# First products moved into the gelu blocks of a pipelined macaron layer (mixture FFN, selective scan, mixture FFN)

### What is the reference?

```python
x = x + 0.5 * ffn(layernorm(x))
x = x + ssm(layernorm(x))
x = x + 0.5 * ffn(layernorm(x))

def ffn(x):
    idx = argmax(softmax(x @ Wg + bg))
    h = gelu(einsum('th,ehi->tei', x, W1) + b1)      # first product, all experts
    y = einsum('tei,eih->teh', h, W2) + b2           # second product
    return y[idx]

def ssm(x):
    xn = rmsnorm(x) * norm_w
    x_path, z = split(xn @ in_proj_w.T)
    x_path = silu(causal_conv4(x_path) + conv_b)
    dt_x, B, C = split(x_path @ x_proj_w.T)
    dt = softplus(dt_x @ dt_proj_w.T + dt_proj_b)
    h[t] = exp(dt[t] * A) * h[t-1] + dt[t] * x_path[t] * B[t]
    y[t] = sum_n(h[t] * C[t]) + D * x_path[t]
    return (y * silu(z)) @ out_proj_w.T + x
```

### What does the change do?

The work is the same; its place in the engines' lists changes. A first product now has a place (slot, number) in TensorE's list and another one in ScalarE's. The first products of experts 0, 1 and 2 of the second FFN move to slot 15 of the iteration before, and the others stand in slots 1, 2, 3, 5 and 6. The first two of the first FFN move from slots 9 and 10 to places late in slots 8 and 9. In each gelu block one copy of PH (expert 0 of the first FFN, expert 2 of the second) stands between the two gelus. The gate of the second FFN comes behind a first product of its slot, the output projection ahead of the second product of slot 4, and its addition on VectorE and the statistics behind it one slot earlier. The sum of the last states moves from slot 1 to slot 0 of TensorE's list.

```diff
--- before.py
+++ after.py
@@ -46,8 +46,8 @@
 
 
 STAGES = [("ln_f1", 3, 0, 1, 0), ("gate_f1", 3, 1, 2, 1), ("z0", 1, 0, 2, 2), ("z1", 1, 1, 3, 2),
-          ("out", -1, 0, 4, 2), ("oh_f1", 3, 1, 5, 1), ("bc", 1, 0, 6, 0), ("dt1", 1, 1, 6, 1),
-          ("dt0", 1, 0, 7, 0), ("ln_f2", -1, 1, 9, 0), ("gate_f2", -1, 0, 10, 0), ("oh_f2", -1, 1, 12, 0),
+          ("out", -1, 0, 4, 1), ("oh_f1", 3, 1, 5, 1), ("bc", 1, 0, 6, 0), ("dt1", 1, 1, 6, 1),
+          ("dt0", 1, 0, 7, 0), ("ln_f2", -1, 1, 9, 0), ("gate_f2", -1, 0, 10, 1), ("oh_f2", -1, 1, 12, 0),
           ("ln_p", 2, 0, 13, 0), ("x1", 2, 1, 14, 0), ("x0", 2, 0, 14, 1)]
 PE_AT = {name: at for name, _, _, *at in STAGES}
 G_SEQ = [(name, bank, off) for name, off, bank, _, _ in sorted(STAGES, key=lambda stage: stage[3:])]
@@ -55,7 +55,7 @@
 
 ACT_AT = {"ln_f1": 1.5, "silu": 4.0, "bc": 6.0, "dt1": 6.5, "dt0": 7.0, "soft": 7.0, "gelu_f2": 7.5,
           "ln_f2": 9.5, "ln_p": 13.5, "taps": 14.5, "gelu_f1": 15.5}
-DVE_AT = {"gated1": 1.5, "y_f2": 1.5, "gate_f1": 3.0, "out": 5.5, "oh_f1": 6.0, "stats_f2": 6.0, "gated0": 9.5,
+DVE_AT = {"gated1": 1.5, "y_f2": 1.5, "gate_f1": 3.0, "out": 4.5, "oh_f1": 6.0, "stats_f2": 5.0, "gated0": 9.5,
           "y_f1": 10.0, "stats_p": 10.5, "gate_f2": 11.0, "stats_f1": 12.0, "oh_f2": 13.0, "tap01": 15.0, "tap2": 15.5}
 POOL_AT = {"root_f2": 6.5, "norm_f2": 7.0, "dt": 8.0, "dtx": 8.5, "root_p": 11.0, "norm_p": 12.0, "root_f1": 12.5,
            "norm_f1": 13.0}
@@ -63,10 +63,16 @@
          "c2": 14, "dt1": 15, "c3": 15}
 
 
-W1_AT = [[(s, k, 3) for s, k in ((9, 0), (10, 0), (11, 0), (12, 0), (12, 1), (13, 0), (14, 0), (15, 0))],
-         [(s, k, -2) for s, k in ((1, 0), (2, 0), (3, 0), (3, 1), (4, 0), (5, 0), (6, 0), (7, 0))]]
-W2_AT = [[(s, 2) for s in (4, 6, 8, 8, 8, 9, 9, 9)], [(s, -2) for s in (10, 11, 12, 13, 14, 14, 15, 15)]]
-W1_ORDER = sorted((s, k, w, e, off) for w in range(2) for e, (s, k, off) in enumerate(W1_AT[w]))
+
+
+W1_AT = [[(8, 2, 7, 3, 3), (9, 2, 9, 0, 3), *[(s, 0, s, 0, 3) for s in (10, 11, 12, 13, 14, 15)]],
+         [(15, 1, 15, 0, -1), (15, 2, 15, 1, -1), (15, 3, 15, 3, -1), (1, 0, 0, 0, -2), (2, 0, 2, 0, -2),
+          (3, 0, 3, 0, -2), (5, 0, 4, 2, -2), (6, 0, 6, 0, -2)]]
+
+W2_AT = [[(s, 1, 2) for s in (4, 6, 8, 8, 8, 9, 9, 9)],
+         [(s, k, -2) for s, k in ((10, 1), (11, 1), (12, 1), (13, 1), (14, 1), (14, 1), (15, 1), (15, 2))]]
+W1_ORDER = sorted((s, k, w, e, off) for w in range(2) for e, (s, k, _, _, off) in enumerate(W1_AT[w]))
+W1_TAKES = sorted((s, k, w, e, off) for w in range(2) for e, (_, _, s, k, off) in enumerate(W1_AT[w]))
 W1_PLACE = {(w, e): n for n, (_, _, w, e, _) in enumerate(W1_ORDER)}
 
 D_AT = {8: 0, 12: 1}
@@ -83,9 +89,14 @@
     return [(w, e, off) for at, k, w, e, off in W1_ORDER if (at, k) == (s, place)]
 
 
-def w2_units(s):
-
-    return [(w, e, off) for w in range(2) for e, (at, off) in enumerate(W2_AT[w]) if at == s]
+def w1_takes(s, place):
+
+    return [(w, e, off) for at, k, w, e, off in W1_TAKES if (at, k) == (s, place)]
+
+
+def w2_units(s, place):
+
+    return [(w, e, off) for w in range(2) for e, (at, k, off) in enumerate(W2_AT[w]) if (at, k) == (s, place)]
 
 
 def g_uses(i, name):
@@ -444,7 +455,7 @@
                 if not it.has(off):
                     return
                 if e == 0:
-                    made = it if w == 0 else it.before()
+                    made = it if off == LN_OFF[w] else it.before()
                     made.wait_read(pe, g_free, f"oh_f{w + 1}")
                 it.wait_unit(pe, ph_free, w, e, 0)
                 nc.tensor.matmul(PH[:, :], Lm[:, e, :], ohT[:, w, :], start=True, stop=False)
@@ -547,7 +558,7 @@
                     for unit in w1_units(s, 0):
                         first_product(it, *unit)
                     stages(it, s, 1)
-                    if s == 1 and it.has(-1):
+                    if s == 0 and it.has(-1):
                         sum_states(it, -1, 7)
                     if s % 2 == 1 and s > 1 and it.has(0):
                         sum_states(it, 0, (s - 3) // 2)
@@ -555,10 +566,11 @@
                         nc.tensor.matmul(Y[:, :], Dd[:, D_AT[s], :],
                                          xs[:, it.i0 % 2, D_AT[s]].rearrange("p b l -> p (b l)"),
                                          start=False, stop=False)
-                    for unit in w2_units(s):
-                        second_product(it, *unit)
-                    for unit in w1_units(s, 1):
-                        first_product(it, *unit)
+                    for k in (1, 2, 3):
+                        for unit in w1_units(s, k):
+                            first_product(it, *unit)
+                        for unit in w2_units(s, k):
+                            second_product(it, *unit)
                     stages(it, s, 2)
 
             schedule(body)
@@ -584,32 +596,41 @@
                 it.wait_unit(act, ph_full, w, e, 1)
                 nc.scalar.copy(hs[:, w, e, :], PH[:, :]).then_inc(ph_free, 1)
 
-            def gelus(it, w):
-
-                it.wait_unit(act, ph_free, w, E - 1, 1)
+            def take_units(it, s, k):
+                for unit in w1_takes(s, k):
+                    take_first(it, *unit)
+
+            def gelus(it, w, s, off):
+
+                if it.has(off):
+                    it.wait_unit(act, ph_free, w, E - 1, 1)
                 for k in range(2):
-                    a = hs[:, w, 4 * k:4 * (k + 1)].rearrange("p e t -> p (e t)")
-                    nc.scalar.activation(a, a, ACT.Gelu).then_inc(gelu[w], 1)
-                nc.scalar.preload_act_table_set(EXP_LN)
-
-            def decays(it, off, s):
-
-                for u in (2 * s, 2 * s + 1):
-                    h, q, m = place(s)
-                    g = 2 * m + u % 2
-                    if s % 8 == 0 and u % 2 == 0:
-                        it.wait(act, dt_in[h], off, 16, 16)
-                    last = [v for v in range(u) if v % NA == u % NA]
-                    if last:
-                        back, v = 0, last[-1]
-                    else:
-                        back, v = 1, [v for v in range(UN) if v % NA == u % NA][-1]
-                    if v // 2 in POOL_C:
-                        it.wait(act, scan, off - back, UN, v + 1)
-                    else:
-                        it.wait(act, prod, off - back, NV, on_dve(v + 1))
-                    nc.scalar.activation(dA[u % NA][:, :], dt_rep[:, h, g, :], ACT.Exp,
-                                         scale=A[:, h, g, q:q + 1]).then_inc(decay, 1)
+                    if it.has(off):
+                        a = hs[:, w, 4 * k:4 * (k + 1)].rearrange("p e t -> p (e t)")
+                        nc.scalar.activation(a, a, ACT.Gelu).then_inc(gelu[w], 1)
+                    if k == 0:
+                        take_units(it, s, 3)
+                if it.has(off):
+                    nc.scalar.preload_act_table_set(EXP_LN)
+
+            def make_decay(it, off, u):
+
+                s = u // 2
+                h, q, m = place(s)
+                g = 2 * m + u % 2
+                if s % 8 == 0 and u % 2 == 0:
+                    it.wait(act, dt_in[h], off, 16, 16)
+                last = [v for v in range(u) if v % NA == u % NA]
+                if last:
+                    back, v = 0, last[-1]
+                else:
+                    back, v = 1, [v for v in range(UN) if v % NA == u % NA][-1]
+                if v // 2 in POOL_C:
+                    it.wait(act, scan, off - back, UN, v + 1)
+                else:
+                    it.wait(act, prod, off - back, NV, on_dve(v + 1))
+                nc.scalar.activation(dA[u % NA][:, :], dt_rep[:, h, g, :], ACT.Exp,
+                                     scale=A[:, h, g, q:q + 1]).then_inc(decay, 1)
 
             def stages(it, t):
                 c = (it.i0 + 1) % 2
@@ -653,10 +674,10 @@
                     nc.scalar.activation(sp[:, :, :], sp[:, :, :], ACT.Exp, scale=-1.0).then_inc(soft, 1)
                     it.wait(act, soft, 1, 2, 1)
                     nc.scalar.activation(sp[:, :, :], sp[:, :, :], ACT.Ln, bias=1.0).then_inc(soft, 1)
-                if t == ACT_AT["gelu_f2"] and it.has(-2):
-                    gelus(it, 1)
-                if t == ACT_AT["gelu_f1"] and it.has(3):
-                    gelus(it, 0)
+                if t == ACT_AT["gelu_f2"]:
+                    gelus(it, 1, int(t), -2)
+                if t == ACT_AT["gelu_f1"]:
+                    gelus(it, 0, int(t), 3)
 
             def body(it):
                 if it.i0 == FIRST + 1:
@@ -664,13 +685,14 @@
                     nc.scalar.copy(Wxdt[:, :, :].rearrange("p k m -> p (k m)"), Y[:, :]).then_inc(combined, 1)
                 for s in range(SLOTS):
                     stages(it, s)
-                    for unit in w1_units(s, 0):
-                        take_first(it, *unit)
                     off, t = (s + LEAD_X) // SLOTS, (s + LEAD_X) % SLOTS
+                    take_units(it, s, 0)
```

(8 more changed lines are left out.)

### What does the profiler show before the change?

How to read it: one execution, slowest core, us unless ns; L and a number is a source line. 1 busy time by engine, 2 the same in 40 slices (tenths; PEclk the granted TensorE clock), 3 DMA queues, 4 the chain that set the end, 5 groups by cost and what they waited for, 6 DMA issues and landing times.

```text
span 1553.2 us, 16302 instructions
## 1 busy us (share of the span) xinstructions
PE 1254.8 (81%) x5188; PEld 613.9 (40%) x5188; DVE 1060.3 (68%) x1713; ACT 872.8 (56%) x1171; POOL 1066.0 (69%) x900
## 2 busy tenths in 40 slices
PE   3776858698988988898888988898888878767676
PEld 1333414244343434344343434344343435333343
DVE  2022878868777776768777776778777777979810
ACT  0245655574756657574756557574756566464422
POOL 1026788978586777778586777778586777988500
PEclk9978878798788879888888889898888888888776
DMA  3005141404032322214132322204132322232000
GB/s 81 1 0 198 38 161 42 157 28 161 25 118 79 117 89 103 89 26 173 29 121 76 118 88 91 101 26 173 26 115 78 113 86 104 95 110 88 5 3 14
DMA packets 60405, 130.02 MB, mean 84 GB/s; under 512 B 7744, under 2 KB 26864, under 8 KB 52128
## 3 DMA queue, kind: packets, MB, share of 16 engines
q1 hardware_dynamic: 60320, 128.98, 24.5%
HBM read 106.94 MB, written 22.02 MB: 83 GB/s over the span
## 4 chain that ended last, share of the span: by engine, by line
PE 42%; ACT 31%; DVE 16%; issue 7%; POOL 2%; SPq 1%; ACTq 0%; DMA 0%; DVEq 0%; POOLq 0%
PE PH L451 15%; PE G L440 8%; ACT dA L611 8%; PE PY L466 7%; ACT hs L592 7%; DVE dA L737 6%; PE PH L450 4%; ACT hs L585 4%; DVE hb L735 3%; PE G L520 3%; ACT L592 3%; DVE hb L741 3%; PE Y L478 3%; ACT L593 3%; DVE xs L754 2%
## 5 line engine op out<-in xcount | busy, mean ns | idle before, releaser
L914 POOL TENSOR_TENSOR hb<-dtx_rep,bs 128x1024 f32<-128x1024 f32 x256 | 597.6, 2355 | 0.0
L737 DVE TENSOR_TENSOR_SCAN dA<-dA,hb 128x512 f32<-128x512 f32 x352 | 429.5, 1220 | 62.3 <-ACT dA L611 55.5
L611 ACT ACTIVATE dA<-dt_rep,A 128x512 f32<-128x512 f32 x512 | 338.8, 688 | 147.8 <-DVE hb L741 138.3
L585 ACT COPY hs<-PH 128x512 f32<-128x512 f32 x256 | 149.5, 584 | 431.9 <-PE PH L451 431.6
L451 PE MATMUL PH<-xnT,W 128*128 128x512 f32 x512 | 360.9, 794 | 0.0
L466 PE MATMUL PY<-W,hs 128*128 128x128 f32 x2048 | 325.9, 308 | 0.0
L466 PEld LDWEIGHTS PY<-W,hs 128*128 128x128 f32 x2048 | 282.8, 211 | 100.0 <-issue 88.1
L922 POOL TENSOR_TENSOR hb<-hb,cs 128x1024 f32<-128x1024 f32 x80 | 188.3, 2354 | 186.5 <-DVE hb L735 186.5
L735 DVE TENSOR_TENSOR_SCAN hb<-dA,hb 128x512 f32<-128x512 f32 x160 | 186.9, 1210 | 150.1 <-ACT dA L611 146.1
L741 DVE TENSOR_TENSOR hb<-dA,cs 128x512 f32<-128x512 f32 x352 | 243.5, 692 | 25.2 <-DVE dA L737 0.9
L478 PE MATMUL Y<-hb,Sel 128*32 128x512 f32 x1024 | 168.4, 733 | 16.0 <-DVE hb L741 8.6
(11 more groups left out here) (85 smaller groups left out, 1171.5 us busy)
## 6 DMA issues: line engine op xcount, KB each, us to landing
dtx_rep<-dtx_rows SPq DMA_DIRECT2D x32, 1024.0 KB, 6.6
dt_rep<-dt_rows SPq DMA_DIRECT2D x32, 1024.0 KB, 7.6
bs<-bc_rows SPq DMA_DIRECT2D x64, 256.0 KB, 3.7
cs<-bc_rows SPq DMA_DIRECT2D x64, 256.0 KB, 4.6
dtx_rows<-dtx SPq DMA_DIRECT2D x32, 256.0 KB, 2.5
dt_rows<-dt SPq DMA_DIRECT2D x32, 256.0 KB, 2.6
X<-in_x SPq DMA_DIRECT2D x16, 256.0 KB, 3.0
out<-X SPq DMA_DIRECT2D x16, 256.0 KB, 2.4
```

The source lines that it names most:

```text
L585: nc.scalar.copy(hs[:, w, e, :], PH[:, :]).then_inc(ph_free, 1)
L611: nc.scalar.activation(dA[u % NA][:, :], dt_rep[:, h, g, :], ACT.Exp, scale=A[:, h, g, q:q + 1]).then_inc(decay, 1)
L737: nc.vector.tensor_tensor_scan(a, a, x_in_hb, 0.0, ALU.mult, ALU.add).then_inc(scan, 1)
L914: nc.gpsimd.tensor_tensor(hb[:, s % HR], dtx_rep[:, h, 2 * m:2 * m + 2, :], bs[:, q, None, :].broadcast_to([P, 2, CH]), ALU.mult).then_inc ...
```

### How long did it take before?

| what | value |
|---|---|
| time, median of 3 runs | 1550.01 us |
| lowest and highest run | 1549.31, 1573.08 us |
| the profiled execution's own time, and its span | 1555.03 us, 1553.2 us |
| granted TensorE clock, mean | 0.837 of full speed |
| busy: TensorE, VectorE, ScalarE, GpSimd | 1254.8, 1060.3, 872.8, 1066.0 us |
| chain that ended last, by engine | PE 42%, ACT 31%, DVE 16%, issue 7% |

### What did the forecast say?

The prediction took the hand-over through the single bank PH as the bound, with no engine full. About 2.5 us at slots 9 to 10 plus 1.5 at the chunk's end, 4 us over 15 chunks, 60 us: 1490 us, range 1440 to 1545.

### What happened to the run time?

Faster: a run takes 3.9% less time than it did.

The changed kernel takes 1493.5 us (median of 4 runs) against 1551.66 us for the kernel before (median of 4 runs): a ratio of 0.9612, 95% interval 0.9592 to 0.9631. The medians differ by 58 us. One run of the kernel before, 1573.08 us, was in a slower state and does not count in the ratio. The forecast was 1490 us.

What follows compares the result with a forecast made beforehand.

Steps and rivals of the forecast that it cites:

- The prediction's path: Bank PH between TensorE and ScalarE: PH free sooner, ScalarE's decays earlier, so the scan that needs them can go on.
- 4 us a chunk over 15 chunks: Whole kernel: savings around both gelu blocks give 4 us a chunk, over 15 full chunks 60 us.
- 2.5 us a chunk (37 us): Slots 9 to 10: the gate's 1.87 us leaves the path to the next copy, saving about 2.5 us.
- the two longest waits of ScalarE: ScalarE's waits for PH right after a gelu block, 4.56 and 4.51 us, to lose about 2.5 us together.
- an idle time of TensorE: Before the gate of the second FFN: TensorE's idle 3.35 us was to fall to about 1.3.
- PH free some 3 us earlier: In the gelu blocks: a copy between the two gelus was to free PH some 3 us earlier.
- 1.5 us a chunk, 22 us: End of the chunk: three products, 4.5 us, go into 6.5 us of idle time; about 1.5 us becomes time.
- The feared way to end slower: Slot 15: copies delay the next decays, VectorE waits about 2 us more a chunk; about 1580 us; slower by over 2%: 0.13.
- stay as it is (30 us): TensorE's clock: if it stays as it is, the gain is about 30 us.
- stop falling (up to 100 us): TensorE's clock: if it no longer falls after stalls, the gain is up to 100 us.

### Why was the prediction right, and which terms were off?

**The main cause.** The time falls by 58 us because TensorE's list holds work that is ready, above all first products, where it used to stall around ScalarE's gelu blocks. Putting back the first FFN's side (the two early products, the copy between the gelus and the gate) cost 29 us, putting back the second FFN's side (three products in slot 15, one of them copied between the gelus, and the last sum of states) 23 us. With both put back, only 9 to 10 us of gain were left, so the parts nearly add up. In the eleven steady chunks that a trace shows, a chunk went from 86.26 to 82.00 us.

**What passes the gain on.** The prediction's path was: ScalarE waits less for the single bank PH, its decays come earlier, and the scan on VectorE waits less. The table has one run of each kernel, with busy times of the whole span and waits from 400 to 940 us.

| kernel | time, us | chunk, us | VectorE waits for ScalarE and TensorE, us a chunk | ScalarE waits for PH, us a chunk | TensorE busy, us |
|---|---|---|---|---|---|
| before | 1551.66 | 86.26 | 18.9 | 25.1 | 1254.8 |
| only the output and the statistics earlier | 1543.44 | 85.75 | 17.9 | 25.2 | 1249.5 |
| before, with work added in TensorE's stalls | 1536.02 | 84.28 | 16.4 | 21.5 | 1296.3 |
| changed, first FFN's side put back | 1522.24 | 84.90 | 15.9 | 25.1 | 1232.6 |
| changed, second FFN's side put back | 1516.92 | 83.14 | 15.8 | 14.9 | 1222.1 |
| changed, gate alone put back | 1511.11 | 83.09 | 14.6 | 23.8 | 1242.7 |
| changed, copies behind the second gelu | 1506.25 | 82.64 | 14.4 | 19.5 | 1242.4 |
| changed | 1493.5 | 82.00 | 13.6 | 20.6 | 1232.2 |

VectorE's waits follow the time through all eight kernels. In part that is arithmetic, since its work is the same in all; that these waits are for ScalarE and TensorE is what the traces add. ScalarE's total wait for PH does not follow the time: it is smallest, 14.9 us, in a kernel that is 23 us slower than the changed one. So the sum of the waits for PH is no measure of the gain, and which wait passes it on in each slot is argued and not shown.

**The size of the whole.** The prediction said 4 us a chunk over 15 chunks, 60 us. Measured are 4.26 us a chunk over the eleven steady ones, and 58 us in all. That the total agrees so closely is partly luck, as its terms show.

**The first FFN's side: the wrong waits, and a count that does not hold.** The prediction gave this side 2.5 us a chunk (37 us), all of it out of the two longest waits of ScalarE behind the gelus of the second FFN, and an idle time of TensorE that falls from 3.35 to 1.3 us. The idle time became 1.64 + 0.27 us, and the two long waits fell from 4.56 + 4.51 to 4.43 + 3.07 us, 1.57 us only. The third wait, which the prediction left out, fell from 3.00 to 1.60 us, and all waits for PH from this gelu block to the next one from 18.5 to 15.1 us. With the side put back a chunk took 84.90 instead of 82.00 us, 2.9 us more, so a chunk gains more than forecast and not less. The whole kernel took only 29 us more (26.5 us between the spans of the two traces: 31.9 us more in the eleven steady chunks, and 5.4 us less ahead of them and behind them). Multiplying by 15 chunks does not hold for this side.

What does most of the work in it is the gate's place. With the gate alone back ahead of slot 10's first product, the stall of 3.35 us and both long waits returned at their old sizes in the chunk looked at, and the time rose by 18 us. The gate waits for a copy that stands late in ScalarE's list, and TensorE runs its list in order, so the first product behind the gate waited as well.

**The copy between the gelus.** The prediction named it first, with PH free some 3 us earlier. By the traces the first copy starts 6.27 us after the first gelu in the kernel before and 1.82 us after it in the changed kernel, so it is about 4.4 us earlier. It matters less than that: with the copies moved behind the second gelu the kernel took 1506.25 us, 13 us more, a fifth of the gain. Behind the gelus of the second FFN the table load and two decays already give TensorE 2.6 us to make the next product. Behind those of the first FFN there is the table load alone, and ScalarE then waited 0.29 to 1.46 us for the next product.

**The end of the chunk came out right in total, in part by luck.** The prediction gave 1.5 us a chunk, 22 us, a share of 6.5 us of idle time that it worked out from no row. Putting that side back cost 23 us, but a chunk grew by only 1.14 us, 12.5 us in the eleven steady chunks; 7.6 us more were lost behind them, where the last chunks run out, a part that the prediction gave nothing. The stalls there fell from 6.51 us to 1.17 + 2.27 + 0.48 us. The feared way to end slower, copies ahead of the next chunk's decays that hold VectorE up, did not carry the time: VectorE's total waits for ScalarE fell from 18.9 to 13.6 us a chunk.

**A term was missing.** The prediction gave nothing for the earlier output projection, its addition and the statistics, and they brought 9 to 10 us when changed alone. TensorE's next product into that bank no longer waits 0.74 us for VectorE, but VectorE then waited 2.5 us a chunk for the projection. A chunk became 0.5 us shorter and the start of the kernel 6 us; what brings these 6 us stays open.

**The clock.** The prediction held the clock apart: it could stay as it is (30 us) or stop falling (up to 100 us), two figures that it worked out from no row. Neither came. The clock still falls after both blocks, and the time at the lower level goes from about 26 to 21 us a chunk. TensorE has the same instructions in both kernels and is busy 22.6 us less in the changed one, so even if all of that lay on the path it would be less than half of the gain. And the clock doesn't explain the order of the kernels: with the first FFN's side put back TensorE was busy for the same 1232 us and the kernel took 29 us more, and with the second FFN's side put back the granted clock was 0.89 and the chunk 83.14 us, against 0.87 and 82.00 us with the whole change. With the gate alone put back, or the copies behind the second gelu, TensorE was busy about 10 us longer for 18 and 13 us more time, so there the clock may carry a part. It isn't free, as the next run shows. Extra work put into the stalls of the kernel before cut its time at the lower level from about 26 to 15 us a chunk and its time by 16 us, 2.0 us a chunk. At that rate the 5 us that the change saves are worth 0.9 us of its 4.26; if each such microsecond cost half of itself on the path in both kernels, as a pair at 2.08 instead of 1.13 us suggests, 2.5 us. Both are estimates. The Trainium skill, "TensorE: Matmul & The Clock Gate", section "Terms", puts the penalty at the throttled time times (1 - K/N), half of it at the lower level. By that rule 11 us less would be about 5.5 us, an estimate; the run gained 2.0 us, with its added work paid. How much of the difference is added work on the path and how much is low clock off the path stays open.

### What carries over to other kernels?

When two engines hand work over through one bank, look at the long blocks of the consumer (here 3.7 us of gelu and 1.28 us of table load) and ask what the producer's list holds at that point. An instruction that needs something from behind the block, here the gate, stops everything that stands after it in the list; put it behind work that is ready, before anything finer is tried. And read the clock with the waits: in these kernels it fell after stalls, but a higher mean clock alone was no sign of a faster kernel, and neither was a smaller sum of waits for the bank. Put a change back part by part and look at the length of a chunk beside the whole time, since the end of the pipeline alone held 7.6 of 20.4 us in one case here.

### What did the runs show of the hardware that was not expected?

Work added to TensorE made a kernel faster. With 896 more matmuls in its stalls the kernel before took 1536.02 us instead of 1552.45 us (ratio 0.9901, 0.9886 to 0.9916), while TensorE's granted clock from 400 to 940 us rose from 0.85 to 0.91. The lower level still came back in the chunk that was looked at, behind a stall of 2.47 us. A ScalarE copy between two gelus took 0.57 us, with no table load on either side of it.
